# A two-layer graph network on one core: another order of work on ScalarE and VectorE in the first layer's edge loop

## The chip, the cores and the metric

The kernel runs on one core of a Trainium2 chip. The metric is the device time of one execution in microseconds (us). A core has five engines that run at the same time, each with its own list of instructions: TensorE (PE, matrix products; PEld is its loading of weights), VectorE (DVE), ScalarE (ACT), GpSimd (POOL, which issues the gathers here) and SyncE (SP, which issues the other transfers). They wait for one another through semaphores.

## The reference

A graph of 6250 nodes (128 features) and 100000 edges, sorted by destination. Two layers, each followed by a residual and a layer norm. The edge work of the first layer, on which everything here turns:

```python
msg_in = concat([node_features[row], node_features[col]])   # row = src, col = dst
h = relu(msg_in @ Wm1 + bm1)
h = relu(h @ Wm2 + bm2)
messages = h @ Wm3 + bm3
agg = segment_sum(messages, col) / clip(count, 1)
x = layernorm(x + node_features + update(node_features, agg))
```

The second layer takes, for every edge, a sum of two linear maps and a weighted row, and the maximum over each destination's edges; then a small update and a layer norm.

## The kernel before

The program has four stages: tables per node (the first matrix is applied to nodes, not to edges), the edge loop of the first layer, the node update, and the edge loop of the second layer. Only the edge loop of the first layer (the functions named `short`) is touched by the change.

That loop goes over 196 tiles of 512 edges. `over` runs four tiles (s = 0 to 3) as a loop body, with the first and the last pass written out. For tile t:

- GpSimd gathers 4 x 128 rows of `a_t` by the indices in `ia` into `ga` (L485). The indices of tile t+4 are copied from `src` into `ia` when tile t is at work (`next_rows`, L754, on ScalarE), and this copy's semaphore `s_idx` releases the gathers.
- TensorE, first layer (`pre_short`): two products with the one-hot matrix `sel` (L642) and eight transposes of `ga` (L582) into a pair of PSUM banks, one tile ahead. VectorE makes `sel` two tiles ahead (`selection`, L855).
- ScalarE takes the relu into `h_hi` (`relu1_short`, L743, two halves), VectorE the rounding rest into `h_lo` (`low_part`, L862, two halves).
- TensorE, second layer (`layer2_short`): 24 products in two halves c = 0, 1 of twelve (L657 to L659), into `u_ps[c]`. A half waits until `m_lo` of the tile before has read that bank (`s_mlo`).
- VectorE adds the bias in place (`add_bias`, L868); ScalarE takes the relu into `m_hi` (`relu2_short`, L749); VectorE the rest into `m_lo` (`message_low`, L874).
- ScalarE makes the one-hot `pick` of destinations: four `apart` instructions (`distance`, L760), then one `pick` (`choose`, L765).
- TensorE sums the tile before into segments with `pick` (`segment_sum`, L670, L671); every second tile VectorE adds the result into `agg` (`add`, L887, two instructions behind a load of a register, `value_load`).

The order on each engine is the order in which the code is written. On TensorE: first layer of t+1, second layer of t, segment sum of t-1.

Of the kernel before, what the change touches and what calls it, by code (L numbers as in the profile page):

```python
# [24 lines left out]
G = T // P  # L25
U = 4
# [61 lines left out]
def program(nc, d):  # L88
    ctx = ExitStack()
    with ctx:  # L90
        def sb(name, shape, dt=F32):
            return ctx.enter_context(nc.sbuf_tensor(name, shape, dt))

        def sem(name):
            return ctx.enter_context(nc.semaphore(name))
# [52 lines left out]
        src = sb("src", [P, ROWS], I32)  # L148
# [17 lines left out]
        with ExitStack() as sx:  # L166
            def tmp(name, shape, dt=F32):
                return sx.enter_context(nc.sbuf_tensor(name, shape, dt))
# [224 lines left out]
        with ExitStack() as sx:  # L393
# [4 lines left out]
            ia, ga = tmp("ia", [P, U, G], I32), tmp("ga", [P, U, G, H])  # L398
# [36 lines left out]
            s_idx = sem("l0_idx")  # L435
# [16 lines left out]
            def ends(i, s, ahead):  # L452

                return isinstance(i, int) and i * U + s + ahead >= TILES
# [246 lines left out]
            @block.scalar  # L701
            def _(act):
                def relu1_long(t, s):
                    q = s % 2
                    at_least(act, s_w2, 2 * t - 2)
                    for h in range(2):
                        act.wait_ge(s_pre, 2 * t + h + 1)
                        act.activation(h1[:, q, h, :], pre[q][h][:, :], ACT.Relu).then_inc(s_h1, 1)

                def relu2_long(t, s):  # L710
                    for m in range(2):
                        act.wait_ge(s_w2, 2 * t + m + 1)
                        at_least(act, s_scan, 2 * t - 4 + m + 1)
                        act.activation(h2[:, s % 2, m, :], hid[m][:, :], ACT.Relu, bias=bm2[:, m:m + 1]).then_inc(s_h2, 1)

                def copy_out(t, s):
                    q = s % 2
                    at_least(act, s_st[q], ((t - q) // 2 * 16) if isinstance(t, int) else (t - q) * 8)
                    for c in range(2):
                        act.wait_ge(s_out_ps, 2 * t + c + 1)  # L720
                        act.copy(rowed[:, q, 2 * c:2 * c + 2, :].rearrange("p j f -> p (j f)"), back[c][:, :]).then_inc(s_out, 1)

                def long():
                    relu1_long(0, 0)

                    def body(i):
                        for s in range(U):
                            t = i * U + s
                            if not ends(i, s, 1):
                                relu1_long(t + 1, (s + 1) % U)  # L730
                            relu2_long(t, s)
                            if not (isinstance(t, int) and t == 0):
                                copy_out(t - 1, (s - 1) % U)
                    over(act, body, IT)
                    copy_out(TILES - 1, U - 1)

                def relu1_short(t, s):

                    q = s % 2
                    at_least(act, s_u, 2 * t - 2)  # L740
                    for h in range(2):
                        act.wait_ge(s_pre, 2 * t + h + 1)
                        act.activation(h1_hi[:, q, h, :], pre[q][h][:, :], ACT.Relu).then_inc(s_hi, 1)  # L743

                def relu2_short(t, s, c):
                    q = s % 2
                    act.wait_ge(s_biased, 2 * t + c + 1)
                    at_least(act, s_seg, t - 1)
                    act.activation(m_hi[:, q, 2 * c:2 * c + 2, 0:H], u_ps[c].rearrange("p (j f) -> p j f", f=H),  # L749
                                   ACT.Relu).then_inc(s_mhi, 1)  # L750

                def next_rows(i, s):

                    act.copy(ia[:, s, :], src[:, bass.ds((i * U + U + s) * G, G)]).then_inc(s_idx, 1)  # L754

                def distance(t, s):

                    at_least(act, s_pick, t)
                    for j in range(G):
                        act.activation(apart[:, j, :], lane[:, :], ACT.Abs, bias=col(slot, t * G + j)).then_inc(s_apart, 1)  # L760

                def choose(t, s):
                    act.wait_ge(s_apart, t * G + G)
                    at_least(act, s_seg, t - 1)
                    act.activation(pick0[:, s % 2, :, :], apart[:, :, :], ACT.Relu, bias=one[:, :], scale=-1.0).then_inc(s_pick, 1)  # L765

                def short():
                    act.wait_ge(s_bias_ps, 1)
                    for c in range(2):
                        act.copy(bias[:, H * c:H * c + H], u_ps[c][:, 0:H]).then_inc(s_bias, 1)  # L770
                    relu1_short(0, 0)

                    def body(i):
                        for s in range(U):
                            t = i * U + s
                            if isinstance(t, int) and t == 0:
                                act.wait_ge(s_const, 9)
                            if not ends(i, s, 1):
                                relu1_short(t + 1, (s + 1) % U)
                                if not ends(i, s, U):  # L780
                                    next_rows(i, s)
                            distance(t, s)
                            relu2_short(t, s, 0)
                            choose(t, s)
                            relu2_short(t, s, 1)
                    over(act, body, IT)
                either(act, short, long)

            @block.vector
            def _(dve):  # L790
# [60 lines left out]
                def selection(i, t, s):  # L851

                    dve.wait_ge(s_rel[s], i * 16 + 16)
                    at_least(dve, s_pre, 2 * t - 2)
                    dve.tensor_scalar(sel[:, s % 2, :], rel[:, s, :], in_win[:, :], None, ALU.is_equal).then_inc(s_sel, 1)  # L855

                def low_part(t, s):

                    q = s % 2
                    for h in range(2):  # L860
                        dve.wait_ge(s_hi, 2 * t + h + 1)
                        dve.scalar_tensor_tensor(h1_lo[:, q, h, :], pre[q][h][:, :], 0.0, h1_hi[:, q, h, :].bitcast(F32),  # L862
                                                 ALU.max, ALU.subtract).then_inc(s_lo, 1)

                def add_bias(t, c):

                    dve.wait_ge(s_u, 2 * t + c + 1)
                    dve.tensor_tensor(u_ps[c][:, :], u_ps[c][:, :], bias[:, :], ALU.add).then_inc(s_biased, 1)  # L868
# [77 lines left out]
                def short():  # L946
                    for s in range(U):
                        dve.tensor_copy(ia[:, s, :], src[:, G * s:G * s + G]).then_inc(s_idx, 1)
                    selection(0, 0, 0)
                    selection(0, 1, 1)  # L950
                    tables()
                    low_part(0, 0)
                    dve.wait_ge(s_bias, 2)

                    def body(i):
                        for s in range(U):
                            t = i * U + s
                            if not ends(i, s, 1):
                                low_part(t + 1, (s + 1) % U)
                            if isinstance(t, int) and t == 0:  # L960
                                segment_ends()
                            if isinstance(t, int) and t == 1:
                                segment_ranks()
                            add_bias(t, 0)
                            if not ends(i, s, 2):
                                selection(i + (s + 2) // U, t + 2, (s + 2) % U)
                            add_bias(t, 1)
                            message_low(t, s)
                            if s % 2 == 1 and not (isinstance(t, int) and t < 3):
                                add(2 * i + (s - 3) // 2, s // 2 ^ 1)  # L970
                    over(dve, body, IT)
                    add(TILES // 2 - 1, 1)
                    dve.wait_ge(s_add, TILES)
                    dve.tensor_copy(degree[:, :], agg[:, 0:NB * W2].rearrange("p (b w) -> p b w", w=W2)[:, :, H]).then_inc(s_deg, 1)
# [210 lines left out]
        with ExitStack() as sx:  # L1185
            def tmp(name, shape, dt=F32):
                return sx.enter_context(nc.sbuf_tensor(name, shape, dt))
            ia = tmp("ia1", [P, U, G], I32)
# [7 lines left out]
            s_idx = sem("l1_idx")  # L1196
# [482 lines left out]
```

## Time and profile before

| | |
|---|---|
| time, median of 3 runs | 2277.55 us (2276.87 to 2279.74) |
| the profiled execution | 2277.55 us, its span 2275.7 us |
| TensorE busy | 2073.9 us (91%) |
| VectorE busy | 1541.4 us (68%) |
| GpSimd busy | 1537.1 us (68%) |
| ScalarE busy | 1076.8 us (47%) |

The page cuts the span into 40 slices and gives each engine's busy share in tenths; the edge loop of the first layer fills the slices from about 120 to 1110 us. A timeline row gives start and duration of an instruction, the engine, the line of the kernel, what it writes and reads, and in brackets how long the engine sat idle before it and which instruction released it. A row with x2 or x8 holds that many instructions in a row. "fp32r" and "f32" are number formats. The clock column (PEclk) is the granted clock of TensorE as a share of 2.4 GHz; 0.50 is 1.2 GHz.

### The profile page before, as it was taken

What the parts mean: (1) busy time and instruction counts of PE and PEld (TensorE: products, weight loads), DVE (VectorE), ACT (ScalarE), POOL (GpSimd) and SP (SyncE); (2) the same over time, 40 slices, a digit from 0 to 9 for tenths busy, and PEclk for the clock granted to TensorE, in tenths of its full rate; (3) what the DMA queues carried; (4) which work ended last, traced back from release to release, by engine and by line L of the source; (5) the groups of instructions that cost most, each with busy time, mean ns of one, the idle gap of its engine ahead of it and who ended that gap; (6) DMA issues with size and microseconds to landing.
All of it is one profiled execution on the core that took longest, in us unless ns stands there. A gap on an engine that the chain in (4) does not pass through costs nothing. (4 is left out here: it accounts for less than half of the span.)

```text
span 2275.7 us, 51659 instructions
## 1 busy us (share of the span) xinstructions
PE 2073.9 (91%) x13420; PEld 1905.7 (84%) x13420; DVE 1541.4 (68%) x3315; ACT 1076.8 (47%) x2754; POOL 1537.1 (68%) x1604
## 2 busy tenths in 40 slices
PE   7599999999999999999899689878888987987987
PEld 5499999999999999999899578767777876876776
DVE  5589989898989989898766445445454444455444
ACT  4378787888778787888676111111111111111111
POOL 4367777777777777777200577777777777777774
PEclk8799999999999999999999555565566556556555
DMA  9845555555555555555322333323333333333331
GB/s 297 284 131 154 153 153 153 154 152 155 153 153 155 154 154 153 154 153 155 89 76 78 77 81 82 84 83 82 81 84 82 83 84 82 81 84 82 83 84 48
DMA packets 204429, 276.52 MB, mean 122 GB/s; under 512 B 42717, under 2 KB 158335, under 8 KB 204373
## 3 DMA queue, kind: packets, MB, share of 16 engines
q0 software_dynamic: 64160, 158.63, 25.2%
q1 hardware_dynamic: 140212, 117.23, 18.0%
q8 instruction: 24, 0.39, 0.1%
q14 instruction: 33, 0.26, 0.0%
HBM read 247.73 MB, written 27.96 MB: 121 GB/s over the span
## 5 line engine op out<-in xcount | busy, mean ns | idle before, releaser
L1285 POOL DMA_INDIRECT gp<-p_t,ia x784 | 747.0, 953 | 402.1 <-issue 211.3
L485 POOL DMA_INDIRECT ga<-a_t,ia x784 | 762.4, 972 | 251.5 <-issue 241.9
L1480 ACT COPY rowed<-psum 128x512 f32<-128x512 f32 x196 | 114.9, 586 | 860.9 <-PE psum L1392 860.9
L657 PE MATMUL psum<-wm_hi,h_hi 128*128 128x256 f32 x1568 | 456.1, 291 | 1.7 <-DVE end_at L943 1.2
L658 PE MATMUL psum<-wm_lo,h_hi 128*128 128x256 f32 x1568 | 438.3, 279 | 0.0
L659 PE MATMUL psum<-wm_hi,h_lo 128*128 128x256 f32 x1568 | 438.2, 279 | 0.0
L1529 DVE TENSOR_TENSOR_SCAN sc<-pen,sc,psum 128x512 f32<-128x512 bf16 x196 | 250.8, 1279 | 216.0 <-PE psum L1383 212.0
L1401 PEld LDWEIGHTS psum<-pick,rowed 128*128 128x128 f32 x1568 | 334.3, 313 | 0.9 <-DVE pick L1537 0.7
L1401 PE MATMUL psum<-pick,rowed 128*128 128x64 f32 x1568 | 332.7, 388 | 0.3 <-issue 0.3
L1383 PE MATMUL psum<-diag,gp 128*128 128x128 f32 x784 | 201.4, 406 | 133.6 <-DMA gp<-p_t,ia 133.3
L1383 PEld LDWEIGHTS psum<-diag,gp 128*128 128x128 f32 x784 | 129.0, 202 | 218.5 <-DMA gp<-p_t,ia 201.6
L749 ACT ACTIVATE m_hi<-psum 128x512 fp32r<-128x512 f32 x392 | 234.6, 598 | 150.3 <-DVE psum L868 150.0
L657 PEld LDWEIGHTS psum<-wm_hi,h_hi 128*128 128x128 f32 x1568 | 295.8, 189 | 2.2 <-DVE end_at L943 1.5
L658 PEld LDWEIGHTS psum<-wm_lo,h_hi 128*128 128x128 f32 x1568 | 296.3, 189 | 0.0
L868 DVE TENSOR_TENSOR psum<-psum,bias 128x512 f32<-128x512 f32 x392 | 272.4, 695 | 35.2 <-PE psum L659 35.2
L659 PEld LDWEIGHTS psum<-wm_hi,h_lo 128*128 128x128 f32 x1568 | 295.3, 188 | 0.0
L874 DVE SCALAR_TENSOR_TENSOR m_lo<-psum,m_hi 128x512 fp32r<-128x512 f32 x392 | 268.9, 686 | 29.4 <-ACT m_hi L749 21.7
L862 DVE SCALAR_TENSOR_TENSOR h_lo<-psum,h_hi 128x512 fp32r<-128x512 f32 x392 | 251.7, 684 | 8.9 <-ACT h_hi L743 6.3
L760 ACT ACTIVATE apart<-lane,slot 128x128 f32<-128x128 f32 x784 | 251.8, 401 | 0.0
L743 ACT ACTIVATE h_hi<-psum 128x512 fp32r<-128x512 f32 x392 | 213.3, 596 | 74.8 <-PE psum L582 64.4
L582 PEld LDWEIGHTS psum<-diag,ga 128*128 128x128 f32 x1568 | 184.8, 141 | 35.0 <-DMA ga<-a_t,ia 7.1
L582 PE MATMUL psum<-diag,ga 128*128 128x128 f32 x1568 | 205.1, 274 | 5.6 <-DMA ga<-a_t,ia 5.6
(181 smaller groups left out, 3191.9 us busy)
## 6 DMA issues: line engine op xcount, KB each, us to landing
rel<-rel_t SPq DMA_DIRECT2D x196, 128.0 KB
win<-bb_t SPq DMA_DIRECT2D x392, 64.0 KB
pen<-pen_t SPq DMA_DIRECT2D x196, 128.0 KB, 3.0
bb_t<-bb_s SPq DMA_DIRECT2D x10, 1280.0 KB, 6.8
ga<-a_t,ia POOLq DMA_INDIRECT x784
gp<-p_t,ia POOLq DMA_INDIRECT x784
a_t<-a_s SPq DMA_DIRECT2D x10, 640.0 KB, 5.2
xb<-in_x SPq DMA_DIRECT2D x10, 320.0 KB, 7.1
```

Of the source, the lines that this page charges most:

```text
L485: pool.indirect_dma_start(ga[:, s, j, :], None, a_t, bass.IndirectOffsetOnAxis(ap=ia[:, s, j:j + 1], axis=0)).then_inc(s_g[s], 16)
L582: last = pe.matmul(banks[h][:, P * j:P * j + P], r[:, s, j, at:at + P], ident, is_transpose=True, start=(start and j == 0), stop=(stop and ...
L657: pe.matmul(out, h1_hi[:, q, k, here], wm2_hi[:, k, :], start=(jj == 0 and k == 0), stop=False)
L658: pe.matmul(out, h1_hi[:, q, k, here], wm2_lo[:, k, :], start=False, stop=False)
L659: last = pe.matmul(out, h1_lo[:, q, k, here], wm2_hi[:, k, :], start=False, stop=(jj == 1 and k == 1))
L760: act.activation(apart[:, j, :], lane[:, :], ACT.Abs, bias=col(slot, t * G + j)).then_inc(s_apart, 1)
L862: dve.scalar_tensor_tensor(h1_lo[:, q, h, :], pre[q][h][:, :], 0.0, h1_hi[:, q, h, :].bitcast(F32), ALU.max, ALU.subtract).then_inc(s_lo, 1)
L868: dve.tensor_tensor(u_ps[c][:, :], u_ps[c][:, :], bias[:, :], ALU.add).then_inc(s_biased, 1)
L874: dve.scalar_tensor_tensor(m_lo[:, q, 2 * c:2 * c + 2, :], u_ps[c].rearrange("p (j f) -> p j f", f=H), 0.0, m_hi[:, q, 2 * c:2 * c + 2, 0: ...
L1285: pool.indirect_dma_start(gp[:, s, j, :], None, p_t, bass.IndirectOffsetOnAxis(ap=ia[:, s, j:j + 1], axis=0)).then_inc(s_g[s], 16)
L1383: last = pe.matmul(pre[q][:, P * j:P * j + P], gp[:, s, j, :], ident, is_transpose=True, start=False, stop=(j == G - 1))
L1401: last = pe.matmul(ends_ps[q][:, 0:WIN], rowed[:, q, j, :], pick[:, q, j, :], start=(j == 0), stop=(j == G - 1))
```

## The change

On ScalarE, `distance` of tile t goes ahead of `relu1_short` of tile t+1, `choose` ahead of both `relu2_short`, and the index copy `next_rows` is taken away. On VectorE, the index copy is put behind `low_part`, `selection` ahead of the first `add_bias`, and `add` from the end of the tile to between the two `add_bias`. TensorE, GpSimd and SyncE keep their lists.

```diff
@@ ScalarE
-                def next_rows(i, s):
-
-                    act.copy(ia[:, s, :], src[:, bass.ds((i * U + U + s) * G, G)]).then_inc(s_idx, 1)
-
...
                             if isinstance(t, int) and t == 0:
                                 act.wait_ge(s_const, 9)
+                            distance(t, s)
                             if not ends(i, s, 1):
                                 relu1_short(t + 1, (s + 1) % U)
-                                if not ends(i, s, U):
-                                    next_rows(i, s)
-                            distance(t, s)
-                            relu2_short(t, s, 0)
                             choose(t, s)
-                            relu2_short(t, s, 1)
+                            for c in range(2):
+                                relu2_short(t, s, c)
@@ VectorE
                             if not ends(i, s, 1):
                                 low_part(t + 1, (s + 1) % U)
+                                if not ends(i, s, U):
+                                    dve.tensor_scalar(ia[:, s, :], src[:, bass.ds((i * U + U + s) * G, G)], 1.0, None,
+                                                      ALU.mult).then_inc(s_idx, 1)
...
-                            add_bias(t, 0)
                             if not ends(i, s, 2):
                                 selection(i + (s + 2) // U, t + 2, (s + 2) % U)
+                            add_bias(t, 0)
+                            if s % 2 == 1 and not (isinstance(t, int) and t < 3):
+                                add(2 * i + (s - 3) // 2, s // 2 ^ 1)
                             add_bias(t, 1)
                             message_low(t, s)
-                            if s % 2 == 1 and not (isinstance(t, int) and t < 3):
-                                add(2 * i + (s - 3) // 2, s // 2 ^ 1)
```

The lists of the engines, for one tile. ScalarE before, tile 3 of the first pass; semaphores are named as in the code (`l0_biased` is counted by the bias add, `l0_pre` by TensorE's first layer):

```order
L743 ACTIVATE h_hi<-psum 128x512 [waits l0_pre,l0_u]
L743 ACTIVATE h_hi<-psum 128x512 [waits l0_pre]
L754 COPY ia<-src 128x4
L760 ACTIVATE apart<-lane,slot 128x128 [waits l0_pick]
L760 ACTIVATE apart<-lane,slot 128x128 x3
L749 ACTIVATE m_hi<-psum 128x2x256 [waits l0_seg,l0_biased]
L765 ACTIVATE pick<-apart,one 128x512 [waits l0_seg,l0_apart]
L749 ACTIVATE m_hi<-psum 128x2x256 [waits l0_seg,l0_biased]
```

The same tile on ScalarE in the changed kernel, whose lines are numbered lower by 4 to 6:

```order
L756 ACTIVATE apart<-lane,slot 128x128 [waits l0_pick]
L756 ACTIVATE apart<-lane,slot 128x128 x3
L743 ACTIVATE h_hi<-psum 128x512 [waits l0_pre,l0_u]
L743 ACTIVATE h_hi<-psum 128x512 [waits l0_pre]
L761 ACTIVATE pick<-apart,one 128x512 [waits l0_seg,l0_apart]
L749 ACTIVATE m_hi<-psum 128x2x256 [waits l0_seg,l0_biased] x2
```

The four `apart` now stand between the last `m_hi` of one tile and the `h_hi` that follows. VectorE before, tile 3 with its `add` (`TENSOR_LOAD` and the ISA rows load and use the register that says where to add):

```order
L862 SCALAR_TENSOR_TENSOR h_lo<-psum,h_hi 128x512 [waits l0_hi] x2
L868 TENSOR_TENSOR psum<-psum,bias 128x512 [waits l0_u]
L855 TENSOR_SCALAR sel<-rel,in_win 128x512 [waits l0_pre,l0_rel1]
L868 TENSOR_TENSOR psum<-psum,bias 128x512 [waits l0_u]
L874 SCALAR_TENSOR_TENSOR m_lo<-psum,m_hi 128x512 [waits l0_mhi] x2
L881 TENSOR_LOAD block_i
L881 ISA x2
L887 ISA [waits l0_seg]
L887 SCALAR_TENSOR_TENSOR agg_sum<-psum,in_low,agg_sum 128x258
L887 ISA
L887 SCALAR_TENSOR_TENSOR agg_sum<-psum,in_next,agg_sum 128x258
```

The same tile on VectorE in the changed kernel:

```order
L856 SCALAR_TENSOR_TENSOR h_lo<-psum,h_hi 128x512 [waits l0_hi] x2
L955 TENSOR_SCALAR ia<-src 128x4
L849 TENSOR_SCALAR sel<-rel,in_win 128x512 [waits l0_pre,l0_rel1]
L862 TENSOR_TENSOR psum<-psum,bias 128x512 [waits l0_u]
L875 TENSOR_LOAD block_i
L875 ISA x2
L881 ISA [waits l0_seg]
L881 SCALAR_TENSOR_TENSOR agg_sum<-psum,in_low,agg_sum 128x258
L881 ISA
L881 SCALAR_TENSOR_TENSOR agg_sum<-psum,in_next,agg_sum 128x258
L862 TENSOR_TENSOR psum<-psum,bias 128x512 [waits l0_u]
L868 SCALAR_TENSOR_TENSOR m_lo<-psum,m_hi 128x512 [waits l0_mhi] x2
```

The index copy and `sel` come first, and the register load with both adds stands between the two bias adds.

## Rows read from the trace of the kernel before

**Rows 1.** The page: slices of TensorE and of its granted clock.

```profile
PE   7599999999999999999899689878888987987987
...
PEclk8799999999999999999999555565566556556555
```

**Rows 2.** Windows (busy PE, PEld, DVE, ACT, POOL; clock, DMA); groups from 300 to 900.

```profile
300.00:500.00 200.00, 200.00 (x1642) 194.32 (x1641) 180.43 (x314) 159.59 (x391) 151.96 (x157) 1.00 0.53 154
...
L485 POOL DMA_INDIRECT ga<-a_t,ia x470 | 457.1, 973 | 144.5 <-issue 144.5
```

**Rows 3.** Timeline of TensorE: where its stretches start.

```profile
601.76 0.64 PE L642 MATMUL psum<-sel,win 128*128 128x512 f32 x2
...
603.03 0.37 PE L657 MATMUL psum<-wm_hi,h_hi 128*128 128x256 f32 x1
...
605.95 0.28 PE L670 MATMUL psum<-m_hi,pick 128*128 128x258 f32 x1
...
606.89 0.63 PE L642 MATMUL psum<-sel,win 128*128 128x512 f32 x2
...
617.12 0.63 PE L642 MATMUL psum<-sel,win 128*128 128x512 f32 x2
```

**Rows 4.** Timeline of ScalarE over one round.

```profile
602.87 1.09 ACT L743 ACTIVATE h_hi<-psum 128x512 fp32r<-128x512 f32 x2
...
603.93 1.28 ACT L760 ACTIVATE apart<-lane,slot 128x128 f32<-128x128 f32 x4
605.46 0.60 ACT L749 ACTIVATE m_hi<-psum 128x512 fp32r<-128x512 f32 x1 [0.25 <-DVE psum L868]
605.96 0.72 ACT L765 ACTIVATE pick<-apart,one 128x512 fp32r<-128x512 f32 x1
606.88 0.60 ACT L749 ACTIVATE m_hi<-psum 128x512 fp32r<-128x512 f32 x1 [0.20 <-DVE psum L868]
608.00 1.09 ACT L743 ACTIVATE h_hi<-psum 128x512 fp32r<-128x512 f32 x2 [0.52 <-PE psum L582]
```

**Rows 5.** Timeline of VectorE from the same round on.

```profile
603.51 1.29 DVE L862 SCALAR_TENSOR_TENSOR h_lo<-psum,h_hi 128x512 fp32r<-128x512 f32 x2
...
606.14 0.70 DVE L868 TENSOR_TENSOR psum<-psum,bias 128x512 f32<-128x512 f32 x1 [0.33 <-PE psum L659]
606.75 1.45 DVE L874 SCALAR_TENSOR_TENSOR m_lo<-psum,m_hi 128x512 fp32r<-128x512 f32 x2
608.54 0.49 DVE L887 SCALAR_TENSOR_TENSOR agg_sum<-psum,in_low,agg_sum 128x258 f32 x1 [0.33 <-issue]
...
609.33 1.28 DVE L862 SCALAR_TENSOR_TENSOR h_lo<-psum,h_hi 128x512 fp32r<-128x512 f32 x2
610.53 0.69 DVE L868 TENSOR_TENSOR psum<-psum,bias 128x512 f32<-128x512 f32 x1
611.13 0.48 DVE L855 TENSOR_SCALAR sel<-rel,in_win 128x512 fp32r<-128x512 bf16 x1
611.52 0.69 DVE L868 TENSOR_TENSOR psum<-psum,bias 128x512 f32<-128x512 f32 x1
612.12 0.68 DVE L874 SCALAR_TENSOR_TENSOR m_lo<-psum,m_hi 128x512 fp32r<-128x512 f32 x1
```

**Rows 6.** Timeline of VectorE: index copies in the second layer's loop.

```profile
1608.00 0.22 DVE L1532 TENSOR_SCALAR ia<-src 128x4 int32 x1
...
1611.87 0.14 DVE L1532 TENSOR_SCALAR ia<-src 128x4 int32 x1
1611.92 0.42 DVE L1537 TENSOR_TENSOR pick<-nth,end_at 128x256 f32<-128x256 f32 x1
```

**Rows 7.** The loop's two ends: a row of TensorE's timeline, and windows.

```profile
116.28 1.22 PE L642 MATMUL psum<-sel,win 128*128 128x512 f32 x2 [7.80 <-DVE sel L855]
...
110.00:120.00 10.00, 3.72 (x16) 3.42 (x17) 8.81 (x18) 3.05 (x7) 4.77 (x4) 0.54 0.35 102
...
1110.00:1120.00 10.00, 8.29 (x69) 7.90 (x68) 7.61 (x13) 6.72 (x16) 0.00 (x0) 1.00 0.01 2
```

## The prediction

> **What bounds the kernel now.** I read the page's slices first, then windows, then one pair of tiles engine by engine. The reader is to see three things.
>
> First, only the edge loop of the first layer is touched, and TensorE never pauses in it: the slices show nines from end to end of it, and from 300 to 500 us it is busy 200.00 of 200.00 us at a granted clock of 1.00 [rows 1, 2]. Its three stretches per tile follow without a hole: the next tile's first layer starts at 601.76, the second layer at 603.03, the segment sum at 605.95, the next round at 606.89, and the third round after the first at 617.12 [rows 3]. So a tile costs (617.12 - 601.76) / 3 = 5.12 us, of which 1.27 are first layer, 2.92 second layer, 0.94 segment sum. Whatever is done off TensorE can make this stage shorter only at its edges; it can make it longer.
>
> Second, ScalarE and VectorE have little air, and it lies in waits. In the round shown ScalarE waits 0.25, 0.20 and 0.52 us [rows 4], VectorE 0.33 for TensorE and 0.33 at the load of a register [rows 5]. GpSimd's gathers (470 in 600 us, 457.1 us busy and 144.5 between them [rows 2]) make 1.28 us each, 5.12 a tile: in step with TensorE, so a slower tile gives them room.
>
> Third, ScalarE leads from one tile to the next only through a short path. It runs `h_hi` of tile t+1, then the four `apart`, and reaches `m_hi` of tile t when VectorE has added the bias [rows 4]. The `apart` run beside VectorE's `h_lo` (603.93 to 605.21 against 603.51 to 604.80): they lie on nobody's path.
>
> **The change part by part.** Order on ScalarE becomes: four `apart` of t, `h_hi` of t+1, `pick`, `m_hi` twice. Order on VectorE: `h_lo` of t+1, index copy, `sel`, first bias add, in odd tiles the two `agg_sum` adds, second bias add, `m_lo` twice. Both engines start their instructions in program order in every row shown, so this closes a ring: `h_hi`(t+1) releases `h_lo`(t+1); VectorE goes on to the second bias add of t; that releases the second `m_hi` of t; behind it ScalarE must do the four `apart` of t+1 before `h_hi`(t+2). A tile can't be shorter than one turn. Start to start, an even tile:
>
> `h_hi` to `h_lo` 0.64 (602.87 to 603.51); two `h_lo` 1.20 (609.33 to 610.53); index copy, below; `sel` 0.39 (611.13 to 611.52); first bias add 0.60 (610.53 to 611.13); second bias add to `m_hi` 0.74 (606.14 to 606.88); `m_hi` to the next instruction 0.50 (605.46 to 605.96); four `apart` 1.18, being their 1.28 less the 0.10 by which such an instruction's successor starts before its end (`m_hi` 0.60 long, successor after 0.50) [rows 4, 5].
>
> The index copy has not run on VectorE in this loop. The nearest row is the same instruction in the second layer's loop: it starts at 1611.87 and its successor at 1611.92 [rows 6], 0.05 us; the upper end is the 0.22 of the longest row there. I take 0.05, because there too another instruction stood ahead to cover its address work. What its going saves on ScalarE lies off the ring.
>
> Even turn: 0.64 + 1.20 + 0.05 + 0.39 + 0.60 + 0.74 + 0.50 + 1.18 = 5.30 us, already over 5.12.
>
> In odd tiles the adds come between the bias adds. In the loop, `h_lo` started 1.13 us after the end of `m_lo` with them (606.75 + 1.45 to 609.33), and an instruction whose inputs are there starts 0.08 before the end (609.33 + 1.28 against 610.53): 1.21. Of this, 0.33 is the wait at the register load; were that hidden, 0.88 would be left, the lower end [rows 5]. Before, this time lay after `m_lo`, beside TensorE's work; now it stands ahead of the second bias add. Odd turn: 5.30 + 1.21 = 6.51. Two tiles: 11.81 against 10.24, 1.57 more.
>
> Is anything later than this ring? Take `h_hi` of an odd turn as 0: the first `m_lo` ends at 0.64 + 1.20 + 0.05 + 0.39 + 0.60 + 1.21 + 0.60 + 0.68 = 5.37, where 0.60 and 0.68 are the second bias add's pitch and the `m_lo` [rows 5]. The second layer of t+1 starts there and TensorE's round of 5.12 is over at 10.5; the even turn's first `m_lo` ends at 6.51 + 4.16 = 10.67, so it waits some 0.2. The next round ends at 15.8 and waits for 17.2: 1.4. Together 1.57, as it must be. TensorE's other releases come in time: from its start at 5.4, the second half of layer two is ready 3.11 later (603.03 to 606.14), at 8.5, and wanted at 9.4; the first layer of t+3 allows `h_hi` at 5.4 + 2.92 + 0.94 + 1.11 = 10.4 (606.89 to 608.00), wanted at 11.8 [rows 3 to 5]. The index copy now stands behind `h_lo` but is used three tiles on. So TensorE, which set the pace, waits about 1.6 us in 11.8, and the ring sets it.
>
> Edges: in the first tile TensorE waits 7.80 us for `sel` [rows 7], which moves ahead of a bias add, 0.60 as above. But there too ScalarE then has four `apart`, 1.18, between `m_hi` and `h_hi`. I take nothing for it; bounds -0.6 and +0.6.
>
> Sum: 196 tiles less the first three, 96 pairs: 96 x 1.57 = 151 us. The profiled execution reads 2277.55 us (span 2275.7 and 1.85 around it), which is also the median shown, so 2277.55 + 151 = 2428 us.
>
> Own bounds. Low: adds 0.88 and four `apart` 0.08 shorter in each turn, as far as rows 4 and 5 leave the overlap open: 11.81 - 0.33 - 0.16 = 11.32, 96 x 1.08 = 104, 2381. High: index copy 0.22 (+0.34 a pair), `apart` with their full 1.28 (+0.20), and the loop's jump, which now stands on the ring every fourth tile and which no row shows bare (taken as no more than the 0.33 of the register load, +0.17 a pair): 12.52, 96 x 2.28 = 219, 2497.
>
> **The clock.** TensorE will pause 1.4 us in each pair. The rows: from 1110 to 1120 us, at the loop's end, TensorE was busy for 8.29 of 10 us and the granted clock stayed at 1.00 (2.4 GHz); from 110 to 120, with the pause of 7.80 us in it, TensorE was busy for 3.72 and the clock was 0.54, mostly the lower level (1.2 GHz) [rows 7]. Here it will be busy some 10.2 of 11.8 us. The Trainium skill, "TensorE: Matmul & The Clock Gate", section "A second HAM failure mode: psum-queue depth-cycling", says that short pauses between groups of matmuls can make the clock swing between its two levels, so that throughput falls though most matmuls look full speed. By that rule this change would cost the level too, and the time would be the second rival's below; by the rows it costs the pauses alone.
>
> **Rivals.**
> 1. The ring does not close: ScalarE's `apart` hide somewhere, and only VectorE's new order counts. For it: ScalarE idles 0.97 us in the round shown [rows 4]. Against: these waits lie before `m_hi` and `h_hi`, and `h_hi` now stands behind the `apart`. `h_lo` at 1.75 after a round's start (601.76 to 603.51), then 1.20 + 0.05 + 0.39 + 0.60 + 1.21 + 0.60 + 0.68 = 6.48, TensorE wants it at 5.12 + 1.27 = 6.39, and some 0.05 for the signal: 0.14 x 96 = 13 us, 2291 us.
> 2. TensorE's clock falls in its new pauses. At the lower level two matmuls of the first layer took 1.22 us instead of 0.64 [rows 3, 7], 1.9 times; a tile would be 9.7 us and TensorE the bound. If one tile in four falls there: 49 x (9.7 - 5.9) = 186 more, 2614 us. Against: the window of 1110 to 1120.
> 3. Not slower: the waits of ScalarE swallow the `apart`, VectorE's shorter idle swallows the adds, and TensorE keeps 5.12; what is left is the earlier `sel`, 0.60, so 2277 us, or less if ScalarE's lost index copy counts. It decides if two turns come to 10.24 or less, that is if my sum is 1.57 too long. Against: the even turn alone is over 5.12, and no term of it is below its row.
>
> **How the numbers follow.** The forecast 0.83, its own range 2381 to 2497; rival 1 0.06, rival 2 0.07, rival 3 0.04. The range leaves out the very ends and both rivals 1 and 2: 2385 to 2490. A change under 0.2% (4.6 us) can't be told from none here: rival 3 gives faster 0.02 and same 0.02, one more hundredth of same from the low end of rival 1; slower 0.95.
>
> **What would show it.** Right: rounds of 6.5 and 5.3 us in turn, from `h_hi` to `h_hi`; ScalarE idle before `m_hi` only; no idle before `apart` or `h_hi`; TensorE idle before L657, released by `m_lo`, about 1.4 us in every other tile; VectorE idle before `h_lo`, released by `h_hi`; the clock at 1.00; the rest of the program unchanged. Wrong: `h_hi` released by TensorE, or equal rounds, or a clock that leaves 1.00 in the loop.

## The result, and the profile after

The changed kernel takes 2402.14 us (median of 4 runs, 2401.15 to 2405.14) against 2277.21 us: 1.0549 times, with a 95% interval of 1.053 to 1.0566. That is 125 us more; forecast were 151. The profiled execution has a span of 2399.5 us.

The page's slices of TensorE and of its granted clock, which answer [rows 1], then the window that answers [rows 2] (busy us of PE, PEld, DVE, ACT, POOL; clock, DMA) and the page's group of the gathers:

```profile
PE   7599999999999999999989969888989889989898
...
PEclk8799999999999999999999955656565655565655
...
300.00:500.00 200.00, 186.80 (x1461) 173.89 (x1461) 163.14 (x312) 137.69 (x313) 130.46 (x138) 1.00 0.46 137
...
L485 POOL DMA_INDIRECT ga<-a_t,ia x784 | 745.1, 950 | 391.0 <-issue 243.2
```

The same stretch of 200 us now holds 1461 matmul records instead of 1642, so a tile takes about 5.12 x 1642 / 1461 = 5.75 us. The slices still read nine, since a slice at 93% is a nine too; the window shows what they hide. The clock stayed at 1.00. GpSimd, which was in step with TensorE, now has time left: its idle before gathers grew from 251.5 us on the page of before to 391.0.

TensorE's timeline of two rounds and a bit, answering [rows 3]; in brackets the idle time and what ended it:

```profile
701.59 0.63 PE L642 MATMUL psum<-sel,win 128*128 128x512 f32 x2
703.79 0.39 PE L657 MATMUL psum<-wm_hi,h_hi 128*128 128x256 f32 x1 [0.69 <-DVE m_lo L868]
...
707.66 0.63 PE L642 MATMUL psum<-sel,win 128*128 128x512 f32 x2
...
713.09 0.63 PE L642 MATMUL psum<-sel,win 128*128 128x512 f32 x2
...
715.11 0.39 PE L657 MATMUL psum<-wm_hi,h_hi 128*128 128x256 f32 x1 [0.51 <-DVE m_lo L868]
...
718.99 0.63 PE L642 MATMUL psum<-sel,win 128*128 128x512 f32 x2
```

Rounds of 6.07, 5.43 and 5.90 us, and the waits stand before L657 and are ended by `m_lo`. Read alone, this says that VectorE's `m_lo` is late. The two engines that feed it show why. ScalarE, answering [rows 4]:

```profile
710.11 1.07 ACT L743 ACTIVATE h_hi<-psum 128x512 fp32r<-128x512 f32 x2
711.07 0.72 ACT L761 ACTIVATE pick<-apart,one 128x512 fp32r<-128x512 f32 x1
713.12 0.60 ACT L749 ACTIVATE m_hi<-psum 128x512 fp32r<-128x512 f32 x1 [1.33 <-DVE psum L862]
714.50 0.60 ACT L749 ACTIVATE m_hi<-psum 128x512 fp32r<-128x512 f32 x1 [0.78 <-DVE psum L862]
715.09 1.29 ACT L756 ACTIVATE apart<-lane,slot 128x128 f32<-128x128 f32 x4
716.28 1.05 ACT L743 ACTIVATE h_hi<-psum 128x512 fp32r<-128x512 f32 x2
```

and VectorE, answering [rows 5]:

```profile
710.72 1.29 DVE L856 SCALAR_TENSOR_TENSOR h_lo<-psum,h_hi 128x512 fp32r<-128x512 f32 x2 [0.95 <-ACT h_hi L743]
711.93 0.16 DVE L955 TENSOR_SCALAR ia<-src 128x4 int32 x1
712.00 0.48 DVE L849 TENSOR_SCALAR sel<-rel,in_win 128x512 fp32r<-128x512 bf16 x1
712.39 0.69 DVE L862 TENSOR_TENSOR psum<-psum,bias 128x512 f32<-128x512 f32 x1
712.99 0.47 DVE L881 SCALAR_TENSOR_TENSOR agg_sum<-psum,in_low,agg_sum 128x258 f32 x1
713.39 0.47 DVE L881 SCALAR_TENSOR_TENSOR agg_sum<-psum,in_next,agg_sum 128x258 f32 x1
713.78 0.68 DVE L862 TENSOR_TENSOR psum<-psum,bias 128x512 f32<-128x512 f32 x1
714.38 1.44 DVE L868 SCALAR_TENSOR_TENSOR m_lo<-psum,m_hi 128x512 fp32r<-128x512 f32 x2
```

Neither engine is full, and each waits for the other in every turn: ScalarE before `m_hi` for the bias add (twice in a turn with adds), VectorE before `h_lo` for `h_hi`. Nothing waits before `apart` or `h_hi`. That is the ring, one odd turn of it, and the starts of its steps can be added up: 0.61 to `h_lo`, 1.21 for it, 0.07 index copy, 0.39 `sel`, 1.39 from bias add to bias add with the adds between, 0.72 to `m_hi`, 0.59 to `apart`, 1.19 to the next `h_hi`: 6.17, which is 716.28 less 710.11. Most odd turns are longer, 6.34 and 6.22 in turn near 300 us; over the loop an odd turn takes 6.26 in the mean and an even one 5.27. What they hold beyond this one shows in experiments 5 and 9.

### The profile page after: what moved, and what is told of

The parts are those of the page before. It is cut to its first block and busy times, and to the rows that moved or that the text cites. A ratio compares the mean times of both kernels' runs of the same rounds, so it can differ in the third digit from the quotient of the medians.

```text
span 2399.5 us, 51705 instructions
## 1 busy us (share of the span) xinstructions
PE 2148.2 (90%) x13420; PEld 1932.2 (81%) x13420; DVE 1559.3 (65%) x3507; ACT 1052.5 (44%) x2562; POOL 1517.8 (63%) x1604
## 5 line engine op out<-in xcount | busy, mean ns | idle before, releaser
L485 POOL DMA_INDIRECT ga<-a_t,ia x784 | 745.1, 950 | 391.0 <-issue 243.2
L657 PE MATMUL psum<-wm_hi,h_hi 128*128 128x256 f32 x1568 | 459.4, 293 | 75.2 <-DVE m_lo L868 69.9
L657 PEld LDWEIGHTS psum<-wm_hi,h_hi 128*128 128x128 f32 x1568 | 295.0, 188 | 121.0 <-DVE m_lo L868 116.1
L1398 PEld LDWEIGHTS psum<-pick,rowed 128*128 128x128 f32 x1568 | 343.2, 321 | 1.2 <-DVE pick L1534 0.7
L1398 PE MATMUL psum<-pick,rowed 128*128 128x64 f32 x1568 | 340.6, 396 | 0.3 <-issue 0.3
L1380 PE MATMUL psum<-diag,gp 128*128 128x128 f32 x784 | 206.3, 414 | 109.0 <-DMA gp<-p_t,ia 108.6
L868 DVE SCALAR_TENSOR_TENSOR m_lo<-psum,m_hi 128x512 fp32r<-128x512 f32 x392 | 260.2, 685 | 14.2
L862 DVE TENSOR_TENSOR psum<-psum,bias 128x512 f32<-128x512 f32 x392 | 260.1, 686 | 3.3 <-PE psum L659 3.3
```

The lines of the kernel that those rows point to most:

```text
L485: pool.indirect_dma_start(ga[:, s, j, :], None, a_t, bass.IndirectOffsetOnAxis(ap=ia[:, s, j:j + 1], axis=0)).then_inc(s_g[s], 16)
L657: pe.matmul(out, h1_hi[:, q, k, here], wm2_hi[:, k, :], start=(jj == 0 and k == 0), stop=False)
L868: dve.scalar_tensor_tensor(m_lo[:, q, 2 * c:2 * c + 2, :], u_ps[c].rearrange("p (j f) -> p j f", f=H), 0.0, m_hi[:, q, 2 * c:2 * c + 2, 0: ...
L1380: last = pe.matmul(pre[q][:, P * j:P * j + P], gp[:, s, j, :], ident, is_transpose=True, start=False, stop=(j == G - 1))
L1398: last = pe.matmul(ends_ps[q][:, 0:WIN], rowed[:, q, j, :], pick[:, q, j, :], start=(j == 0), stop=(j == G - 1))
```

## The experiments

Times of the first four compare with 2276.62 us for the kernel before on the same chip, of the next three with 2276.49, of the last two with 2276.75.

**1. The changed kernel with `apart` back behind `h_hi`.** Only ScalarE's list is touched; VectorE keeps its new one.

```diff
-                            distance(t, s)
                             if not ends(i, s, 1):
                                 relu1_short(t + 1, (s + 1) % U)
+                            distance(t, s)
                             choose(t, s)
```

> The changed kernel, with the four apart put back behind h_hi; VectorE keeps its new list. Ring theory: without their 1.17 us the turns are 5.27 - 1.17 = 4.10 and 6.19 - 1.17 = 5.02, both under TensorE's 5.12, so TensorE never waits again and the time is 2277 us, within 3. Rival (VectorE's new order alone makes m_lo late for TensorE): the extra 125 us stay, about 2400.

Measured: 2276.90 us, ratio 1.0005 (0.9994 to 1.0016). All of the loss is gone, with the adds, the index copy and `sel` still where the change put them. ScalarE's `h_hi` is again released by TensorE, and the window has TensorE full:

```profile
707.16 1.09 ACT L743 ACTIVATE h_hi<-psum 128x512 fp32r<-128x512 f32 x2 [0.55 <-PE psum L582]
...
300.00:500.00 200.00, 200.00 (x1643) 194.41 (x1642) 183.49 (x353) 162.29 (x352) 152.48 (x157) 1.00 0.55 154
```

**2. The kernel before with `apart` alone ahead of `h_hi`.**

```diff
+                            distance(t, s)
                             if not ends(i, s, 1):
                                 relu1_short(t + 1, (s + 1) % U)
                                 if not ends(i, s, U):
                                     next_rows(i, s)
-                            distance(t, s)
```

> The kernel before, with nothing changed but the four apart, which go ahead of h_hi. Ring theory: an even turn is 5.27 less the index copy on VectorE (0.07), plus some 0.11 since pick stands between the two m_hi, 5.31; an odd one has the agg_sum adds behind m_lo, which make the next h_lo some 0.2 late, 5.5. A pair 10.8 against 10.24: 96 x 0.56 = 54, 2331 us. Rival (VectorE's new order): no change, 2277.

Measured: 2333.18 us, 1.0247 (1.0225 to 1.0268). One move of four short instructions makes the ring by itself, and the size comes out of the turns: `h_hi` started at 702.53 and 708.07, 5.54 us, and the turns beside it took 5.30, a pair 0.60 more than 10.24.

**3. The changed kernel with the adds back at the end of the tile.**

```diff
-                            if s % 2 == 1 and not (isinstance(t, int) and t < 3):
-                                add(2 * i + (s - 3) // 2, s // 2 ^ 1)
                             add_bias(t, 1)
                             message_low(t, s)
+                            if s % 2 == 1 and not (isinstance(t, int) and t < 3):
+                                add(2 * i + (s - 3) // 2, s // 2 ^ 1)
```

> The changed kernel, with the agg_sum adds put back to the end of the tile. Ring theory: even turn 5.27; in odd ones the adds lie off the ring but make the next h_lo some 0.16 late, 5.43; a pair 10.70, 96 x 0.46 = 44, 2321 us. If the adds in the middle are not what makes the turns unequal, 2402 stays. On the register load: if it is slow (0.33 of idle) only where VectorE has just waited for ScalarE ahead of it, the 0.33 is back here.

Measured: 2328.20 us, 1.0229 (1.0208 to 1.025), 7 us over the expectation. The turns are 5.46, 5.39, 5.34 and 5.27 us over four tiles; the 5.39 is a turn whose `apart` starts 0.1 late behind `m_hi`, which the expectation lacked and which is some 5 us over the loop (see the loop's jump below). The wait at the register load is back:

```profile
706.63 1.29 DVE L868 SCALAR_TENSOR_TENSOR m_lo<-psum,m_hi 128x512 fp32r<-128x512 f32 x2
708.28 0.49 DVE L881 SCALAR_TENSOR_TENSOR agg_sum<-psum,in_low,agg_sum 128x258 f32 x1 [0.36 <-issue]
```

**4. The kernel before with the adds alone moved**, between the two bias adds.

```diff
+                            if s % 2 == 1 and not (isinstance(t, int) and t < 3):
+                                add(2 * i + (s - 3) // 2, s // 2 ^ 1)
                             add_bias(t, 1)
                             message_low(t, s)
-                            if s % 2 == 1 and not (isinstance(t, int) and t < 3):
-                                add(2 * i + (s - 3) // 2, s // 2 ^ 1)
```

> The kernel before, with nothing changed but the agg_sum adds, which go between the two bias adds. Ring theory: ScalarE's list is the old one, no ring; from the start of TensorE's round the first m_lo ends at 1.75 + 1.20 + 0.60 + 0.39 + 0.79 + 0.60 + 0.68 = 6.01, wanted at 6.39: 2277 us, within 3. Rival (m_lo late by VectorE's order): 2290 to 2400. On the adds: 0.79 between the bias adds if the load's wait comes from the wait ahead of it, 1.21 if it belongs to the adds.

Measured: 2277.61 us, 0.9999 (0.9989 to 1.001). With experiment 1, VectorE's order does no harm where no ring runs through it. The rows:

```profile
699.77 0.70 DVE L868 TENSOR_TENSOR psum<-psum,bias 128x512 f32<-128x512 f32 x1
700.38 0.48 DVE L855 TENSOR_SCALAR sel<-rel,in_win 128x512 fp32r<-128x512 bf16 x1
700.98 0.48 DVE L887 SCALAR_TENSOR_TENSOR agg_sum<-psum,in_low,agg_sum 128x258 f32 x1
...
701.77 0.69 DVE L868 TENSOR_TENSOR psum<-psum,bias 128x512 f32<-128x512 f32 x1
```

From the first add to the bias add behind it are 0.79. But the add starts 0.60 after `sel`, where a bias add starts 0.39 after it in the kernel before: 0.21 are still lost at the register load. From bias add to bias add it is 2.00, and without 0.60 and 0.39 for the first bias add and `sel` 1.01: neither the 0.79 nor the 1.21 of the expectation, but between them.

**5. The changed kernel with the index copy back on ScalarE**, behind `h_hi`.

```diff
                                 relu1_short(t + 1, (s + 1) % U)
+                                if not ends(i, s, U):
+                                    act.copy(ia[:, s, :], src[:, bass.ds((i * U + U + s) * G, G)]).then_inc(s_idx, 1)
                             choose(t, s)
```

and the `tensor_scalar` on VectorE taken out.

> The changed kernel, with the index copy given back to ScalarE, behind h_hi. Ring theory: it leaves the ring, where it took 0.07 a turn; 193 x 0.07 = 14 less, 2388 us. Rival (the index copy on VectorE is a main cost, through later gathers): 2300 or less. Rival (it costs nothing): 2402.

Measured: 2370.55 us, 1.0407 (1.0391 to 1.0422): 32 us less than the changed kernel, not 14. The 0.07 is there, even turns are 5.20. But odd turns, near 300 us, are 5.98 or 5.99 where the changed kernel has 6.22 and 6.34: 0.24 to 0.35 less, not 0.07. So moving the index copy had more prices than its own time; experiment 9 looks for the larger one.

**6. The changed kernel with the adds one place later**, behind the second bias add.

```diff
+                            add_bias(t, 1)
                             if s % 2 == 1 and not (isinstance(t, int) and t < 3):
                                 add(2 * i + (s - 3) // 2, s // 2 ^ 1)
-                            add_bias(t, 1)
                             message_low(t, s)
```

> The changed kernel, with the agg_sum adds one place later, behind the second bias add and ahead of m_lo. Ring theory: the ring leaves VectorE at the second bias add, so the adds are off it and both turns are 5.27; a pair 10.54, 96 x 0.30 = 29, 2306 us. Rival (TensorE waits because m_lo is late): m_lo is no earlier than before, 2402 stays.

Measured: 2336.09 us, 1.0256 (1.0241 to 1.0271). 66 us of 125 go by moving the adds behind the instruction where the ring leaves VectorE, though the adds still stand ahead of `m_lo`. The size was 30 us off: turns of 5.57, 5.38, 5.41 and 5.49 from 304 us on instead of 5.27. The same two additions show as in the changed kernel's odd turns: over the loop 0.15 a pair for a slow `sel` and 0.06 for `apart` some 0.1 late behind `m_hi` every fourth tile. Another 0.07 lies between the first bias add and `apart`, where in some turns the second bias add waits for TensorE (0.17 at 718.56). The pair of 10.81 makes 96 x 0.57 = 55, 2332 us; the last 4 stay open.

**7. An attempt to beat both: the kernel before with an earlier start.** On VectorE, in the first pass alone, `sel` of tile 2 ahead of the tables, and `end_at` ahead of `h_lo`.

```diff
+                            if isinstance(t, int) and t == 1:
+                                segment_ranks()
                             if not ends(i, s, 1):
                                 low_part(t + 1, (s + 1) % U)
                             if isinstance(t, int) and t == 0:
+                                selection(i + (s + 2) // U, t + 2, (s + 2) % U)
                                 segment_ends()
-                            if isinstance(t, int) and t == 1:
-                                segment_ranks()
                             add_bias(t, 0)
-                            if not ends(i, s, 2):
+                            if not ends(i, s, 2) and not (isinstance(t, int) and t == 0):
                                 selection(i + (s + 2) // U, t + 2, (s + 2) % U)
```

> The kernel before, with two moves in the written-out first pass alone: sel of tile 2 ahead of the tables of tile 0 on VectorE, and the table end_at ahead of h_lo of tile 2. The loop is untouched. If the 7.80 us wait of TensorE for sel and the 1.20 for end_at are on the path that sets the loop's start: TensorE's second layer of tile 1 starts some 3 us earlier, 2274 us. If other waits of that stretch (the bias add behind the tables) hold it anyway: 2277.

Measured: 2275.94 us, 0.9996 (0.9987 to 1.0004), no gain. The second layer of tile 1 did start earlier, at 119.36 instead of 121.71, and yet the next round starts at 125.59, where it was 125.60. Its rows, and a window with the clock:

```profile
119.36 0.58 PE L657 MATMUL psum<-wm_hi,h_hi 128*128 128x256 f32 x1 [5.65 <-DVE end_at L943]
...
124.64 0.28 PE L670 MATMUL psum<-m_hi,pick 128*128 128x258 f32 x1
...
125.59 0.63 PE L642 MATMUL psum<-sel,win 128*128 128x512 f32 x2
...
120.00:122.00 2.00, 2.00 (x11) 2.00 (x11) 0.50 (x1) 0.00 (x0) 1.47 (x2) 0.50 0.23 66
```

Out of a pause of 5.65 us TensorE came at a clock of 0.50, and 24 matmuls took 5.28 us instead of 2.92 (they start at 119.36, the next group at 124.64). What was won before the pause was paid back behind it.

**8. The same, with TensorE kept at work in the pause.** 48 transposes of the identity into a free bank, whose results nobody uses.

```diff
+                                pe.wait_ge(s_lo, 4)
+                                for _ in range(48):
+                                    pe.transpose(pre[1][0][:, 0:P], ident, ident)
                                 pe.wait_ge(s_rank, 3)
```

> The kernel with sel and end_at moved ahead in the first pass, and on TensorE 48 transposes of the identity into a bank that is free then, in the pause of 5.65 us ahead of the second layer of tile 1 (their results are not used). If that kernel gained nothing because TensorE came out of the pause at the lower level of its clock (second layer of tile 1 from 119.36 to 124.64 us, 0.21 a matmul): the level stays at 1.00, that stretch takes 2.9 us instead of 5.3, and the loop starts some 2.4 us earlier: 2273.6 against 2276. If something else holds the loop's start: no change, 2276.

Measured: 2271.65 us, 0.9978 (0.9969 to 0.9988), 0.22% faster than the kernel before.

```profile
114.81 5.40 PE L695 MATMUL psum<-diag 128*128 128x128 f32 x48
120.62 0.39 PE L657 MATMUL psum<-wm_hi,h_hi 128*128 128x256 f32 x1 [0.41 <-DVE end_at L946]
...
123.53 0.28 PE L670 MATMUL psum<-m_hi,pick 128*128 128x258 f32 x1
...
124.48 0.64 PE L642 MATMUL psum<-sel,win 128*128 128x512 f32 x2
...
120.00:122.00 2.00, 1.59 (x13) 1.38 (x12) 1.76 (x4) 1.12 (x4) 0.95 (x1) 1.00 0.02 4
```

The level stays at 1.00, the 24 matmuls take 2.91 us, 2.4 less than in experiment 7, and the loop's rounds run 1.1 us earlier though the tables came about a microsecond later in this execution. The median gained 5 us. Of the rest, the profiles of experiment 7 and of this one show where a part lies: in the node update, which no edit touches, TensorE's wait of 2.31 us ahead of the second transpose of `agg_sum` is missing here.

```profile
1126.68 0.48 PE L1046 MATMUL psum<-diag,agg_sum 128*128 128x128 f32 x1 [2.31 <-issue]
```

in experiment 7, and here

```profile
1122.24 0.66 PE L1049 MATMUL psum<-diag,agg_sum 128*128 128x128 f32 x2 [3.11 <-PEq L393]
```

Why that wait is gone stays open, so only the part ahead of the loop is shown to come from the clock.

**9. The changed kernel with the index copy behind `sel`.** The ring holds the same instructions in another order; the gathers are released 0.4 us later.

```diff
                             if not ends(i, s, 2):
                                 selection(i + (s + 2) // U, t + 2, (s + 2) % U)
+                            if not ends(i, s, U):
+                                dve.tensor_scalar(ia[:, s, :], src[:, bass.ds((i * U + U + s) * G, G)], 1.0, None,
+                                                  ALU.mult).then_inc(s_idx, 1)
                             add_bias(t, 0)
```

> The changed kernel, with the index copy one place later on VectorE, behind sel; the ring holds the same instructions. If the 0.18 us that sel takes more in odd turns comes from a gather that GpSimd started some 0.54 us ahead of it: the gathers, which the index copy releases, move some 0.4 later and sel takes 0.48 in both turns; odd turns are 0.18 shorter, 96 x 0.18 = 17 less, 2385 us. If the 0.18 belongs to the turn with the register load: 2402 stays.

Measured: 2387.64 us, 1.0495 (1.0479 to 1.051), 14 us less than the changed kernel. Gathers and `sel` of the changed kernel, an odd turn:

```profile
307.75 0.94 POOL L485 DMA_INDIRECT ga<-a_t,ia  x1 [0.30 <-issue]
...
308.29 0.65 DVE L849 TENSOR_SCALAR sel<-rel,in_win 128x512 fp32r<-128x512 bf16 x1
```

and of this kernel:

```profile
306.09 0.94 POOL L485 DMA_INDIRECT ga<-a_t,ia  x1 [0.30 <-issue]
...
306.16 0.48 DVE L849 TENSOR_SCALAR sel<-rel,in_win 128x512 fp32r<-128x512 bf16 x1
```

A `sel` that starts 0.54 us into a gather takes 0.65; one that starts 0.07 into it takes 0.48. The whole loop bears it out: in the changed kernel 81 of 191 `sel` took 0.61 to 0.70, and each of them started 0.49 to 0.60 us into a gather; the other 110 started elsewhere and took 0.48 to 0.54. Here 188 of 192 took 0.47 to 0.50.

## Why the prediction was right or wrong, point by point

- **The ring, and that it sets the pace: right, and shown.** Experiment 1 opens it and the loss is gone; experiment 2 makes it in the old kernel. The even turn was forecast at 5.30 and is 5.27. The signs named for it are there: both engines wait where it said, `apart` and `h_hi` never do, and the waits of TensorE end with `m_lo`.
- **The adds on the ring: right in place, the term mis-sized.** Forecast 1.21, measured 0.79 (712.39 to 713.78 less the 0.60 of a bias add), which is 0.09 under the lower end of 0.88 too. The 0.33 of idle at the register load belonged to the place, not to the adds: 0.33 to 0.39 behind `m_lo` (the kernel before, experiments 2 and 3), none behind a bias add (the changed kernel), 0.07 to 0.13 behind a `sel` (experiment 4). I had kept the case without it as the lower end and chosen the wrong one of the two. The trace lists the register load's own rows on VectorE's queue, and they tell what the place does: from the first of them to the add it takes about 1.0 us in the kernel before (607.5 to 608.54) and in experiment 4 (699.9 to 700.98). They start while VectorE still works on what stands in front. In the changed kernel they start at 711.5, when `h_lo`, the copy, `sel` and a bias add keep it busy until 712.99, so the 1.0 is hidden; in the kernel before only the last `m_lo` is in front, which ends at 608.20. What lets them start early there and not here, no run isolates.
- **The index copy: 0.05 forecast, 0.07 measured, and a price that the sum lacked.** It times the gathers so that one of them runs into `sel`. Over the loop `sel` took 554 ns in the mean against 477 before, 0.154 a pair; experiment 9 takes it away by order alone.
- **The loop's jump: taken at nothing, bounded at 0.17 a pair.** Where ScalarE goes from the last tile of a pass to the first of the next, `m_hi` to `apart` takes 0.59 instead of 0.49 (322.47 to 323.06 against 310.97 to 311.46); that odd turn is 0.11 longer than the other, 0.055 a pair. In experiments 2 and 5, where ScalarE keeps the index copy, both take the same over the whole loop; in 3, 6 and 9, where it has none, the 0.1 is there. So taking the copy from ScalarE, which the prediction put off the ring, seems to have cost this; why stays open.
- **The sum.** 2 x 5.27 + 0.79 + 0.154 + 0.055 = 11.54 a pair against 11.81 forecast: 96 x 1.30 = 125 us, as measured. The adds' 0.42 too much outweighed the 0.2 left out. That the forecast was off by 26 us and not by more is in part luck: with the adds right and nothing else changed it would have been 2 x 5.30 + 0.79 = 11.39, 110 us, short by what the two missing prices took.
- **The edges: taken at nothing, bounds 0.6.** In the profiled executions `h_hi` of tile 3 starts at 128.04 against 126.77, 1.27 later. The same row lies between 125.66 and 131.76 in the other kernels' executions, so one execution does not size the term.
- **TensorE's pauses: where forecast, split otherwise.** Forecast 0.2 and 1.4 in turn; from the starts of rounds 0.95, 0.31 and 0.78 (6.07, 5.43 and 5.90 less 5.12). The smaller adds make odd and even turns less unequal. The brackets show less (0.69), since the profile counts the transposes ahead of the pause as busy to their recorded end: in the kernel before L657 starts 0.79 after the first of them (602.24 to 603.03), while their row lasts 1.04.
- **The clock: stayed at 1.00, so rival 2 falls.** The rule that I set against it, in the Trainium skill, "TensorE: Matmul & The Clock Gate", section "A second HAM failure mode: psum-queue depth-cycling", does not bite at pauses of 0.3 to 0.95 us in rounds of 5.4 to 6.1: the clock is 1.00 in every window from 300 to 900 us. The level did fall in another place, in the one pause of 5.65 us in experiment 7; that is a single long pause, not the frequent short ones of the rule.
- **Rival 1 (only VectorE's order counts) falls** by experiments 1 and 4, both within 0.2% of the kernel before; its 13 us were not there either. **Rival 3 (not slower)** falls with the result.

## What to carry to other kernels

Where two engines hand work to each other in program order, write down the turn that leads from an instruction to the same instruction of the next tile, and add up its starts: while that turn is the longest chain, an instruction on it costs its full time whatever the busy shares say, and the same instruction off it cost nothing here (`apart` in experiment 1, the adds in experiment 4). Before filling an engine's idle time with work from elsewhere, see whether another engine waits for what stands behind. A gain just ahead of a long pause of TensorE needs a look at the clock behind the pause.

## What the runs showed of the hardware

- **A gather and `sel` get in each other's way, in a part of the gather.** `sel` took 0.65 instead of 0.48 when it started 0.54 us into a gather; 0.48 when it started 0.07 into one; and in experiment 5, where it started 0.22 ahead, the gather took 1.08 instead of 0.95. The kernel before has this too: one of its eight gathers in two tiles took some 1.18. The Trainium skill, "SBUF — State Buffer", section "Who interferes with whom", says that VectorE, in its modes that use two ports, shares a pair of them with GpSimd, and that the one that issues first holds the pair for its whole instruction while the other is blocked. The trace agrees that the two hinder each other; whether `sel` runs in such a mode, no run shows. "Whole" does not fit the gather's row: `sel` would then have ended 0.48 after the gather, at 309.17, and it ended at 308.94, and in experiment 9 it was not hindered 0.07 us into one.
- **An instruction that loads a register costs by its place**: 0.33 to 0.39 us of idle behind `m_lo`, 0.07 to 0.13 behind a `sel`, none behind a bias add. The load and what belongs to it take about 1.0 us on VectorE's queue (607.5 to 608.54), beside the work in front, and only what is longer than that work shows as idle.
- **Idle work can pay.** 48 matmuls without a use, in a pause, held the clock at 1.00, where it was 0.50 without them, and the loop started 1.1 us earlier. The kernel was 0.22% faster, of which the rest is not shown to come from them.
